# Four-layer perceiver on one core: the last feed-forward layer's shared expert without a gate product, and the end of the kernel in two halves

**Trace summary.** How to read it: one execution, slowest core, us unless ns; L and a number is a source line. 1 busy time by engine, 2 the same in 40 slices (tenths; PEclk the granted TensorE clock), 3 DMA queues, 4 the chain that set the end, 5 groups by cost and what they waited for, 6 DMA issues and landing times.

```text
span 953.2 us, 18564 instructions
## 1 busy us (share of the span) xinstructions
PE 829.9 (87%) x6819; PEld 526.3 (55%) x6834; DVE 646.6 (68%) x1772; ACT 349.1 (37%) x901; POOL 270.7 (28%) x354
## 2 busy tenths in 40 slices
PE   7867976568887989976899899999998999988997
PEld 4435942234645466753565566666664665744764
DVE  4785157978887673437786877777776877876544
ACT  3211528936033423222383122222226854722021
POOL 2013736760720425331271000000005734610000
PEclk9995999979998899998899999999998998999999
DMA  9530420000002302210001111111110000000200
GB/s 356 236 133 23 139 61 1 2 1 1 2 1 78 99 34 89 73 57 10 1 3 34 34 42 33 41 33 41 34 42 33 4 3 1 3 1 1 75 1 22
DMA packets 24893, 44.82 MB, mean 47 GB/s; under 512 B 2960, under 2 KB 20240, under 8 KB 23792
## 3 DMA queue, kind: packets, MB, share of 16 engines
q1 hardware_dynamic: 22832, 39.72, 12.3%
q0 software_dynamic: 1984, 4.07, 1.4%
HBM read 34.66 MB, written 9.11 MB: 46 GB/s over the span
## 4 chain that ended last, share of the span: by engine, by line
PE 63%; DVE 18%; POOL 5%; ACT 4%; issue 4%; DVEq 3%; DMA 2%; SPq 1%; ACTq 0%; POOLq 0%
PE ps L316 56%; POOL work L1423 2%; PE ps L1584 2%; PE ps L1783 2%; DVE stats L260 1%; POOL rstd L282 1%; PE ps L300 1%; POOL big L1410 1%; DVE e L2322 1%; DVE work L1712 1%; DVE et L2164 1%; PE ps L288 1%; DVE moments L263 1%; DMA ctxc<-in_ctx_cols 1%; SPq L958 1%
## 5 line engine op out<-in xcount | busy, mean ns | idle before, releaser
L316 PE MATMUL ps<-xnt,slots 128*128 128x512 f32 x488 | 234.0, 609 | 2.5 <-DVE et L2573 1.0
L316 PEld LDWEIGHTS ps<-slots,big 128*128 128x128 f32 (+1 forms) x1152 | 145.4, 189 | 55.5 <-issue 39.0
L316 PE MATMUL ps<-slots,big 128*128 128x128 f32 (+1 forms) x1152 | 150.0, 276 | 8.3 <-DVE big L2455 4.1
L282 POOL TENSOR_TENSOR rstd<-variance,minus_half 128x4 f32<-128x4 f32 x28 | 28.7, 1024 | 356.1 <-DVE variance L269 349.4
L316 PEld LDWEIGHTS ps<-xnt,slots 128*128 128x128 f32 x488 | 86.4, 195 | 77.3 <-issue 71.1
L2246 ACT ACTIVATE work<-ps 128x512 f32<-128x512 f32 x72 | 43.0, 597 | 146.6 <-PE ps L316 146.6
L288 PE MATMUL ps<-cbs 128*128 128x512 bf16 (+1 forms) x251 | 69.3, 402 | 29.4 <-DVEq L1251 12.2
L1277 DVE SCALAR_TENSOR_TENSOR x<-ps,gcol,x 128x128 f32<-128x128 f32 x288 | 81.1, 344 | 6.7
L2455 DVE TENSOR_TENSOR big<-work,ps 128x512 f32<-128x512 f32 x72 | 49.5, 687 | 45.8 <-ACT work L2246 45.4
L316 PE MATMUL ps<-big,work 64*128 64x128 f32 (+2 forms) x320 | 55.8, 443 | 14.4 <-DVE et L2164 4.5
L288 PEld LDWEIGHTS ps<-cbs 128*128 128x128 bf16 x266 | 27.4, 111 | 63.4 <-DVE variance L269 13.9
(11 more groups left out here) (371 smaller groups left out, 1500.5 us busy)
## 6 DMA issues: line engine op xcount, KB each, us to landing
slots<-in_l2f SPq DMA_DIRECT2D x36, 192.0 KB, 2.3
slots<-in_l1f SPq DMA_DIRECT2D x8, 768.0 KB, 4.5
slots<-in_l0f SPq DMA_DIRECT2D x8, 514.0 KB, 3.7
slots<-in_l3f SPq DMA_DIRECT2D x17, 192.0 KB, 2.4
wsb<-in_weights SPq DMA_DIRECT2D x1, 2660.0 KB, 21.6
made<-slots SPq DMA_DIRECT2D x2, 1024.0 KB, 26.6
rows<-xn SPq DMA_DIRECT2D x4, 512.0 KB, 6.0
et<-made SPq DMA_DIRECT2D x16, 128.0 KB, 2.6
```

The lines of the kernel that those rows point to most:

```text
L282: pool.tensor_tensor(rstd[:, 4 * h:4 * h + 4], variance[:, 4 * h:4 * h + 4], minus_half[:, 4 * h:4 * h + 4], ALU.pow).then_inc(rstd_ready, 1)
L316: return pe.matmul(o, lhs, rhs, start=start, stop=stop)
```

**Starting point.**

| what | before |
|---|---|
| median of 3 executions | 954.78 us (953.23 to 954.91) |
| the profiled execution: its time / its span | 954.99 us / 953.2 us |
| TensorE (PE) busy | 829.9 us (87%) |
| VectorE (DVE) busy | 646.6 us (68%) |
| ScalarE (ACT) busy | 349.1 us (37%) |
| GpSimd (POOL) busy | 270.7 us (28%) |
| mean granted TensorE clock | 0.951 of full speed |

**Reference program.**

```python
def _L3_ffn_ref(hidden_states, gate_w, gate_bias, expert_gate, expert_up, expert_down,
                shared_gate, shared_up, shared_down):
...
    x = hidden_states.reshape(-1, H)
    topk_idx, topk_w = _gate(x, gate_w, gate_bias)
    g = jnp.einsum('th,eih->eti', x, expert_gate)
    u = jnp.einsum('th,eih->eti', x, expert_up)
    outs = jnp.einsum('eti,ehi->eth', jax.nn.silu(g) * u, expert_down)
    outs_t = jnp.transpose(outs, (1, 0, 2))
    gathered = jnp.take_along_axis(outs_t, topk_idx[:, :, None], axis=1)
    final = (gathered * topk_w[:, :, None]).sum(1)
    shared = _mlp(residuals, shared_gate, shared_up, shared_down)
    return final.reshape(orig_shape) + shared
...
    x = x + _L3_ffn_ref(_layernorm(x, axis=-1), ...)
    return x
```

**Modification.** Units 32 and 33 (the shared expert) no longer have a `gate` matmul, and GpSimd no longer writes a picking matrix for them; VectorE multiplies Silu's result by the up projection straight into `h`, without `products`, the drain and the second multiplication. The final addition is two instructions, one for the tokens of each half, each waiting for the last `y` of its own bank, and the output transfer is two transfers of 4 x 128 tokens, each waiting for its addition.

```diff
--- before.py
+++ after.py
@@ -2488,7 +2488,7 @@
         pair_pick = sb("pair_pick", [128, 4, 128], BF16)
 
         def pool_f3(pool):
-            for pair in range(L3F_PAIRS):
+            for pair in range(L3F_PAIRS - 1):
                 if pair >= 4:
                     pool.wait_ge(f3_gate, 2 * (pair - 4) + 2)
                 pool.tensor_copy(pair_pick[:, pair % 4, :].rearrange("p (j c) -> p j c", j=2),
@@ -2537,7 +2537,8 @@
             for u in range(2 * L3F_PAIRS):
                 if u >= EARLY:
                     up(u)
-                gate(u)
+                if u < 2 * L3F_PAIRS - 2:
+                    gate(u)
                 if u:
                     y(u - 1)
             y(2 * L3F_PAIRS - 1)
@@ -2662,12 +2663,18 @@
                     gated(u, early_product(u))
                     continue
                 dve.wait_ge(f3.silu, u + 1)
+                if u >= 2 * L3F_PAIRS - 2:
+                    dve.wait_ge(f3.y, u - 1)
+                    dve.tensor_tensor(h_at(u % 2, 0), silus[:, u % 2, :], bank(2 * (u % 2) + 1), ALU.mult).then_inc(f3.h, 1)
+                    continue
                 dve.tensor_tensor(products[:, u % 2, :], silus[:, u % 2, :], bank(2 * (u % 2) + 1), ALU.mult)\
                     .then_inc(f3_product, 1)
                 dve.drain()
                 gated(u, products[:, u % 2, :])
-            dve.wait_ge(f3.y, 2 * L3F_PAIRS)
-            dve.tensor_tensor(x[:, :, :], x[:, :, :], banks(6, 2, 128), ALU.add).then_inc(x_done, 1)
+            for h in range(2):
+                dve.wait_ge(f3.y, 2 * L3F_PAIRS - 1 + h)
+                dve.tensor_tensor(x[:, 4 * h:4 * h + 4, :], x[:, 4 * h:4 * h + 4, :], banks(6 + h, 1, 128),
+                                  ALU.add).then_inc(x_done, 1)
 
 
         block = ctx.enter_context(nc.Block())
@@ -2698,9 +2705,11 @@
             sp_gated(sp, f2)
             sp.wait_ge(x_done, 9)
             sp_f3(sp)
-            sp.wait_ge(x_done, STAGES)
-            sp.dma_start(out.rearrange("(t p) d -> p t d", p=128), x[:, :, :]).then_inc(x_loaded, 16)
-            sp.wait_ge(x_loaded, 32)
+            for h in range(2):
+                sp.wait_ge(x_done, STAGES + h)
+                sp.dma_start(out[512 * h:512 * h + 512, :].rearrange("(t p) d -> p t d", p=128),
+                             x[:, 4 * h:4 * h + 4, :]).then_inc(x_loaded, 16)
+            sp.wait_ge(x_loaded, 48)
 
         @block.gpsimd
         def _(pool):
```

**Outcome.** Change in run time: -0.24%.

The changed kernel takes 952.73 us, a median of 19 executions (950.39 to 955.00), against 954.77 us before (19 executions, 953.18 to 958.43). The two medians differ by 2.0 us; the ratio estimated for the two sets of executions is 0.9976 with a 95% interval from 0.9968 to 0.9985: 2.3 us faster, somewhere between 1.4 and 3.1 us. The forecast was 952.4 us, 2.4 us faster.

The account below looks back on a forecast made before the run. The prediction took TensorE as the bound up to the last projection, then a serial chain; 0.22 + 0.85 + 0.53 + 0.65 = 2.25 us, or 2.5 us with the faster store, turned 954.78 into 952.4 us, range 951.3 to 953.6 us.

Parts of the forecast that it names:

- One gate matmul off TensorE: Last projection: without unit 32's gate, it and all behind it start 0.22 us earlier; unit 33's gate frees nothing.
- The second product and the drain: Shared units, after Silu: unit 33's second multiplication and drain leave the path, 0.85 us; unit 32's is hidden behind TensorE.
- The halved addition: Final addition: 512 columns take 0.69 us against 1.22 us for 1024, so the path loses 0.53 us.
- The store: Output transfer at the end: 256 KB land in about 2.55 us against 3.2 us for 512 KB, saving 0.65 us.
- the faster case: Output transfer at the end: the smaller store saves perhaps 0.9 us, making the sum 2.5 us.
- The first store out of the way of the second: Output transfers: the first half's store, issued some 1.2 us earlier, should be nearly out of the way by then.
- More than 0.2% faster: Whole kernel: about 952.4 us, 0.25% less, not far beyond the 0.2% line at 952.87 us; chance of faster 0.67.
- The way it could have ended slower: The other 940 us: shifted waits or instruction fetches cost more than the end gains, about 957 us; chance of slower 0.03.

**Why the prediction was right in its chain, and one term of it too small.**

**The main cause.** The kernel ends in one path without slack: TensorE's records, one behind the other up to the last projection, then Silu, multiplication, last down projection, addition and store, each waiting for the one before it. Counted from the gate matmul of the last routed unit (unit 31) to the end of the span, which is called the end stretch here, it took 14.16 us before and 11.65 us after, 2.51 us less. The steps are 0.22 us from a gate matmul, 0.85 us from a multiplication with its drain, 0.53 us from the halved addition and 0.90 us from the halved last store. The measured gain of the whole kernel, 2.3 us (1.4 to 3.1), agrees with that; it is too coarse to exclude a few tenths elsewhere. With the shared expert's units alone changed the end stretch took 13.03 us and the kernel 0.9986 of its time (0.9976 to 0.9997); with the halves alone 12.67 us and 0.9985 (0.9976 to 0.9994). The two parts simply add.

**One gate matmul off TensorE, 0.22 us: right.** The forecast said that of the two gate matmuls removed only that of unit 32 (the shared expert's first half of the tokens) delays anything, because that of unit 33 (the second half) runs while the chain is in Silu and the product. Silu of unit 33 started 5.64 us into the end stretch in place of 5.86. With both matmuls put back, unread, the stretch grew by 0.23 us and not by twice that.

**The second product and the drain, 0.85 us: right.** The forecast took the second product of unit 33 off the path, with the drain ahead of it. In the kernel before VectorE's second multiplication started 0.85 us after the first, of which 0.69 us is the multiplication and 0.16 us the gap before it. In the changed kernel the last down projection waits for one product; measured against Silu's start it begins 0.85 us earlier. Unit 32's second product went too and changed nothing, since TensorE was busy with unit 33's projection then.

**The halved addition, 0.53 us: right.** The forecast had only a half of the final addition behind the last down projection. The addition on the path takes 0.69 us in place of 1.22 us. The first half is added while TensorE works on the last down projection, and costs the path nothing. Half the columns do not take half the time: from 512 and 1024 columns in 0.69 and 1.22 us, 0.53 us is for 512 columns, and by that straight line, an estimate, 0.16 us is left for each instruction. The Trainium skill, in VectorE: DVE Perf Modes, section The TRN2 errata, has (N+151)/0.96 ns for a float32 tensor_tensor addition of N columns. Worked out by that page, an estimate, it is 0.69 us for 512 columns and 1.22 us for 1024, and the additions here, with one operand in PSUM, agree.

**The store, 0.65 us: too small; it gave 0.90 us.** This is the step that missed. The forecast drew a line between two landing times of the profile, 3.2 us for the 512 KB store and 2.4 us for a 192 KB load of weights (the median of 17; they landed in 2.2 to 27.7 us), and read 2.55 us for 256 KB off it. The half store landed in 2.3 us, less than that median of a smaller load. The store and the load do not lie on one line: the two stores alone give 0.9 us for 256 KB, 290 GB/s, and leave, by an estimate from these two sizes, 1.4 us that do not depend on the size. The forecast named 0.9 us only as the faster case, though the traffic of the kernel before, in 40 slices from 935 us to the end, would have given it:

```profile
GB/s 0 0 0 0 0 0 0 0 0 0 0 0 0 0 0 0 0 0 0 0 0 0 0 0 0 0 0 0 0 0 0 0 92 294 290 290 138 0 0 0
```

At 290 GB/s, 256 KB less are 0.90 us less. That the last store does it and not the halved addition is shown: with two additions and one store of 512 KB, the end of the last addition was 3.65 us ahead of the span's end, as before the change (3.66 us), against 2.76 us with two stores. In the other kernels it was 3.60 us with one store, and 2.70 and 2.77 us with two. The Trainium skill, in DMA: Bandwidth & Descriptors, section Anatomy of one DMA, fits a transfer issued by GpSimd with about 2.0 us fixed and its bytes at 436 GB/s; the stores here are issued by SyncE. By that fit, an estimate, the store of 512 KB would take 3.2 us, as was measured, and half of it 2.6 us, where 2.3 us were measured. The measurement decides, and for these stores less is fixed and the rate is lower.

**The first store out of the way of the second: right.** The forecast had the first half's store issued some 1.2 us ahead and nearly done. It was issued 1.34 us ahead, no data moved between the two for about 0.2 us, and both landed in 2.3 us.

**More than 0.2% faster, given a chance of 0.67: so by the ratio, with an interval that leaves it open.** The total was put at 2.25 us, or 2.5 us with a faster store, and the end stretch lost 2.51 us, 0.26%. The ratio of the whole kernel, 0.9976, is 0.24% less, and its interval runs from 0.15 to 0.32% less. That the measured median of 952.73 us lies only 0.3 us from the forecast 952.4 us is closer than these executions can tell: the forecast stood between its two sums, and part of that closeness is luck.

**The way it could have ended slower: did not happen.** It was that waits or instruction fetches shift in the rest of the program, to about 957 us, a time for which the forecast gave no row. The profiles do differ ahead of the edited part, by 1.39 us, and a single pair of profiles would put that down to the change. But executions of the kernel before alone spread over 5.25 us (953.18 to 958.43), with no edit between them. And in the profiles of six kernels the start of unit 31's gate matmul lies on both sides of the kernel before, at 937.5 to 941.0 us, and follows neither part of the change; the table below has them all. Part of the difference stands in two stretches, shown by engine busy time and then granted clock: the kernel before, and then the changed one.

```profile
800.00:820.00 20.00, 20.00 (x353) 13.42 (x350) 15.50 (x34) 15.89 (x58) 13.22 (x26) 0.88 0.01 2
...
840.00:860.00 20.00, 18.55 (x52) 8.51 (x53) 13.13 (x76) 7.19 (x12) 0.27 (x2) 0.91 0.01 1
```

```profile
800.00:820.00 20.00, 20.00 (x425) 13.80 (x423) 18.08 (x40) 17.59 (x62) 15.04 (x29) 1.00 0.01 2
...
840.00:860.00 20.00, 18.53 (x38) 7.58 (x38) 14.11 (x83) 6.47 (x10) 0.00 (x0) 0.87 0.00 0
```

The third figure from the right is the granted clock, 1.00 for 2.4 GHz and 0.50 for 1.2 GHz. From 800 to 820 us the kernel before was at 1.2 GHz for a part of the stretch (0.88 on average) and the changed one was not (1.00). In slices of 2 us the low spell of the kernel before lasts from about 798 to 805 us:

```profile
796.00:798.00 2.00, 0.51 (x4) 0.33 (x4) 1.94 (x2) 0.03 (x1) 0.58 (x2) 1.00 0.00 0
...
800.00:802.00 2.00, 2.00 (x12) 1.11 (x8) 0.75 (x2) 0.72 (x4) 1.31 (x3) 0.50 0.00 0
```

It follows a place where TensorE worked little, 0.51 us of the 2 us from 796 us on. The changed kernel has such a place too (1.42, 1.03 and 1.20 us of work in the three slices from 794 to 800 us), and its clock stayed at 1.00 there.

GpSimd's first instruction of a layer's normalization takes 1.01 us in both kernels, and its start can serve as a mark. For the last two layers the marks of the kernel before are:

```profile
780.52 1.01 POOL L282 TENSOR_TENSOR rstd<-variance,minus_half 128x4 f32<-128x4 f32 x1 [6.47 <-DVE variance L269]
...
836.72 1.01 POOL L282 TENSOR_TENSOR rstd<-variance,minus_half 128x4 f32<-128x4 f32 x1 [5.75 <-DVE variance L269]
```

All six kernels, in us, with the mean granted clock of the stretch in brackets; the instructions between these places are the same in all of them, but for GpSimd's last picking matrix (0.29 us), which the change leaves out. It costs nothing: the stretch behind the second mark takes 102.32 us with it and without it.

| kernel | first mark | first to second mark (clock from 800 to 820 us) | second mark to unit 31's gate matmul (clock from 840 to 860 us) | unit 31's gate matmul |
|---|---|---|---|---|
| before | 780.52 | 56.20 (0.88) | 102.32 (0.91) | 939.04 |
| the whole change | 779.98 | 53.68 (1.00) | 103.99 (0.87) | 937.65 |
| the shared expert's units alone | 782.17 | 56.38 (0.83) | 102.32 (0.91) | 940.87 |
| the halves alone | 783.17 | 53.69 (1.00) | 100.67 (1.00) | 937.53 |
| the whole change, one store | 782.43 | 56.20 (0.83) | 102.32 (0.91) | 940.95 |
| the whole change, gate matmuls back, unread | 781.47 | 56.23 (0.85) | 102.32 (0.91) | 940.02 |

The times of a stretch fall into groups, and the groups go with the clock: between the marks 53.7 us without a low spell and 56.2 to 56.4 us with one; behind the second mark 100.67 us without one, 102.32 us with a short one and 103.99 us with a longer one. So a low spell goes with 1.6 to 3.3 us, as much as the whole change. The spells go with neither part of the change: between the marks the whole change and the halves alone have none, while the units alone have one, and so has the whole change with the unread gate matmuls back, which has the halves too. The 780 us ahead of the first mark add a spread of 3.2 us of their own, whose source was not traced. Why a spell of low clock falls in one execution and not in another was not tried, and one profile of each kernel cannot prove that no edit has a part in it.

**What to carry to other kernels.**

The last instructions of this kernel are a serial chain, and what stands on that chain counts in full, even though the kernel as a whole is bound by TensorE; what runs beside the chain, as unit 33's gate matmul did, counts nothing. Look at the end of other kernels in the same way: drop a multiplication by one, and cut the last addition and the last store so that only a half stands behind the last result. Price a smaller store by the rate of the store itself, not by a line through a load. And where the effect is smaller than the scatter of executions, compare the stretch from a fixed instruction ahead of the edit to the end of the span; that gave 2.51 us from one profile of each, where whole spans differed by 3.9 us.

**What the runs showed of the hardware.**

- A store of 512 KB landed 3.2 us after its issue and one of 256 KB after 2.3 us, while a load of 192 KB took 2.4 us (median of 17). Of two stores of 256 KB issued 1.34 us apart the second was not slower than the first, its data starting 0.2 us behind the first one's: both landed in 2.3 us.
- Spells of the lower granted clock fall in different places in executions of nearly the same program. With the clock at 0.88 or at 1.00 between 800 and 820 us, the same instructions took 56.20 or 53.68 us, and the next stretch 102.32, 103.99 or 100.67 us with the clock at 0.91, 0.87 or 1.00 between 840 and 860 us.
- The end stretch, from unit 31's gate matmul on, which no such spell touched while TensorE still worked, repeated within 0.01 us: the last down projection began 8.08 us into it in both kernels whose shared expert kept gate matmuls and second multiplication, and 7.01 or 7.02 us into it in the three that had neither.
